# First layer with the expert weights standing in TensorE, last expert kept on chip, and a third home for second-layer weights

## The diff under test

1. The first layer's gate and up products change sides: 128 (or 96) weight columns stand in TensorE, and the 288 rows of an expert (32 + 128 + 128) stream past. The activations come out transposed, so their transposes are gone, and the 32-row block is part of the same products; only its down projection is still done from the unsplit weights.
2. The last expert's results are neither scattered nor read back. Its three blocks' results are split in place, and for each token tile six products with 0/1 matrices (`is_row`) put them in token order, which `add_own` weighs and adds. The pairs of the other seven experts are loaded while the last one runs; `fill` writes finite numbers to the rows of `y_rows` that nobody scatters.
3. In the join, the order of units is new, with value products between the tiles; `gu_lo` of the value weights is now made by VectorE, not GpSimd.
4. Attention's running means are closed in steps 6 and 7 of the next group, the last one by VectorE alone, and the output bias is added by one matmul.
5. The second layer's raw gate/up weights get a third home (`THIRD`), item `i + 4` is asked for at block `i`, and item 1 is split ahead of the layer's routing.

```diff
+    OWN_BANKS, OWN_ORDER = (3, 4, 5, 6, 5, 6, 3, 4), (0, 1, 2, 3, 6, 7, 4, 5)
+    WIDE = 2 * P + SHORT
+    GU_PLACES = (1, 0, 1, THIRD, 0, 1, THIRD, 0)
...
-            def short_halves(b, chunks):
-                ...
-                        mm = pe.matmul(to, rowsT_short[:, c, :], both[:, 2 * c:2 * c + 2, j * P:j * P + width],
-                                       start=c == 0, stop=c == KC - 1, tile_position=(0, j * SHORT))
+            def wide_half(i, up):
+                e, p, width = part_of(i)
+                def weights_of(c, low):
+                    first = (2 * c + up) * H + p * P
+                    return (gu_lo if low else gu_hi)[:, e % 2, first:first + width]
+                def rows_of(c, low):
+                    return (rowsT_lo if low else rowsT_hi)[:, e % 2, c * WIDE:(c + 1) * WIDE]
+                return product(ps[0:width, (UP_BANK if up else GATE_BANK) + i % 2, 0:WIDE], weights_of, rows_of)
...
+            def wide_start(i, before):            # on TensorE
+                wide_pair(i)
+                for b in blocks.plain[0][i + 3:i + 4]:
+                    front(b)
+                for e in table_at(0, i):
+                    table(0, e)
...
+            def own_rows(t):                      # on TensorE
+                ...
+                parts = [(k, low) for k in (2, 0, 1) for low in range(2)]
+                for n, (k, low) in enumerate(parts):
+                    many = SHORT if k == 2 else P
+                    mm = pe.matmul(ps[:, OWN_BANKS[t], :], is_row[0:many, k, t, :], own_results(gu_lo if low else gu_hi, k),
+                                   start=n == 0, stop=n + 1 == len(parts))
+            def add_own(t):                       # on VectorE
+                dve.wait_ge(own_full, OWN_ORDER.index(t) + 1)
+                v.scalar_tensor_tensor(out=x_sb[:, t, :], in0=ps[:, OWN_BANKS[t], :], scalar=own_weight[:, t:t + 1],
+                                       in1=x_sb[:, t, :], op0=ALU.mult, op1=ALU.add).then_inc(x_added, 1)
...
+                        if i == 3 * OWN:          # on SyncE, ahead of the last expert
+                            for n in range(4):
+                                sp.wait_ge(h_out[n], 16 * 2)
+                            load_gu(K_ITEM)
+                            load_pairs(0)
                     else:
-                        if i and i + 2 < NE:
-                            load_gu(GU_BASE[1] + i + 2)
                         if i and i + 1 < NE:
                             load_dn(DN_BASE[1] + i + 1)
+                        if i + 4 < NE:
+                            load_gu(GU_BASE[1] + i + 4)
...
+            sp.wait_ge(outT_ready, GROUPS)
+            load_gu(GU_BASE[1] + 3)
...
-    MAX_STEPS = (2, 2, 3, 3, 3, 3)
-    KEY_STEPS = (1, 4)
+    MAX_STEPS = (3, 2, 3, 3, 3, 2)
+    KEY_STEPS = (1, len(MAX_STEPS))
+    MEAN_STEPS = [(g + 1) * TT + (TT - 2 if g + 2 < GROUPS else 2) for g in range(GROUPS - 1)]
...
-            pool.wait_ge(h_ready, TT + QT)
-            nc.gpsimd.tensor_tensor(x_sb[:, 0:QT, :], x_sb[:, 0:QT, :], bias[:].unsqueeze(1).to_broadcast([P, QT, D]),
-                                    ALU.add).then_inc(bias_added, 1)
-            for c in range(GU_CHUNKS):
-                lower(V_ITEM, ATTN_COLS, c, gu_lo_done)
...
+                    if done < GROUPS:
+                        pe.matmul(bank, ones_f[0:1, 0:1].to_broadcast([1, P]), bias[:], start=True, stop=False)
...
+            split_gu(GU_BASE[1] + 1)              # on VectorE, ahead of the second routing
```

More of the change, by code:

```diff
@@ L78, in __init__ @@
         self.kept = self.plain[-1][-2:]
-        self.uses, self.rows_uses = self.count(whole, self.slot), self.count(order, self.rows_slot)
+        self.own = {b for b in order if b[0:2] == (0, experts - 1)}
+        self.uses, self.rows_uses = self.count(whole, self.slot, self.own), self.count(order, self.rows_slot)
+        self.firsts = len(self.plain[0])
     def short(self, b):
@@ L90, in before, with count @@
         return found
-    def count(self, order, place):
+    def count(self, order, place, left_out=()):
         last, found = {}, {}
         for b in order:
-            last[place[b]] = found[b] = last.get(place[b], 0) + 1
+            last[place[b]] = found[b] = last.get(place[b], 0) + (b not in left_out)
         return found
@@ L198, in macaron_block @@
     first_max = max_units(0)
[L199 to L203, removed]
@@ L340, in macaron_block @@
         with ExitStack() as att:
+            with ExitStack() as late:
+                sb(late, "below_bias", [P, 2 * KC * TOK - D])
+                bias = sb(late, "bias", [1, D])
             hT_hi = sb(att, "hT_hi", [P, KC, TOK], F32R)
@@ L505, in run_blocks, with swept @@
                 most = load_count(engine, NE)
+            def swept(last):
+                with engine.If(most > MOST[m]):
+                    engine.wait_ge(y_copied, blocks.n[last])
+                    for n, b in enumerate(blocks.sweep[m]):
+                        sweep(n, b)
             for i in range(len(plain) + 1):
+                if m == 0 and i == 3 * OWN:
+                    swept(plain[i - 1])
                 before = plain[i - 1] if i else None
@@ L509, in run_blocks @@
                 finish(i, before)
[L510 to L513, removed]
+            if m:
+                swept(plain[-1])
         def per_expert(m):
@@ L753, in run @@
                 def run(i, before):
-                    for b in blocks.plain[m][i + 3:i + 4]:
+                    for b in blocks.plain[m][i + 3:i + 4] if m else blocks.plain[0][i + 6:i + 9] if i % 3 == 0 else []:
                         gather(b)
-                    if m and i + 1 < NE:
+                    if m == 0 and i == 3 * (OWN - 2):
+                        fill()
+                    if m and 0 < i < NE - 1:
                         lower(GU_BASE[1] + i + 1, GU_COLS, 0, gu_first_done)
@@ L982, in finish, with start @@
-            def finish(m):
-                def run(i, before):
-                    _, dn = splits_at(m, i) if i < len(blocks.plain[m]) else (None, None)
-                    if dn:
-                        split_dn(*dn)
-                    if before:
-                        back_y(before)
-                return run
+            def start(i, before):
+                plain = blocks.plain[1]
+                for b in front_in(i, False):
+                    front(b)
+                gu, _ = splits_at(i) if i < len(plain) else (None, None)
+                if gu:
+                    split_gu(gu[0], gu[1][:2])
+                if i < len(plain):
+                    gate(plain[i])
+                if before:
+                    back_acts(before)
+                for b in front_in(i, True):
+                    front(b)
+                if gu and gu[1][2:]:
+                    split_gu(gu[0], gu[1][2:])
@@ new lines, in finish, with fronts @@
+            def finish(i, before):
+                _, dn = splits_at(i) if i < len(blocks.plain[1]) else (None, None)
+                if dn:
+                    split_dn(*dn)
+                if before:
+                    back_y(before)
+            def fronts(plain):
+                split_dn(0, range(DN_CHUNKS))
+                for b in plain[0:3]:
+                    front(b)
+            def wide_start(i, before):
+                if i == len(blocks.plain[0]):
+                    return
+                e, p, _ = part_of(i)
+                if p == 0:
+                    split_gu(e + 1, range(0, 1))
+                for b in blocks.plain[0][i + 2:i + 3] if p else []:
+                    front(b)
+                wide_gate(i)
+                if p == 1 and e:
+                    split_dn(e, range(DN_CHUNKS))
+                elif p != 1:
+                    split_gu(e + 1, range(1 + p // 2, 2 + p // 2))
+                wide_hi(i)
@@ new lines, in wide_finish @@
+            def wide_finish(i, before):
+                if i % HT < HT - 1 or i == len(blocks.plain[0]):
+                    return
+                e = i // HT
+                for b in blocks.plain[0][i + 3:i + 4]:
+                    front(b)
+                split_gu(e + 1, range(GU_CHUNKS - 1, GU_CHUNKS))
+                if e == OWN:
+                    split_gu(K_ITEM)
+                for b in blocks.plain[0][i - 2:i + 1]:
+                    if e < OWN:
+                        back_y(b)
+                    else:
+                        own_hi(b)
@@ L1401, in finish, with start @@
-            def finish(m):
-                def run(i, before):
-                    _, dn = splits_at(m, i) if i < len(blocks.plain[m]) else (None, None)
-                    if dn:
-                        split_dn(*dn)
-                return run
+            def start(i, before):
+                plain = blocks.plain[1]
+                for b in front_in(i, False):
+                    front(b)
+                gu, _ = splits_at(i) if i < len(plain) else (None, None)
```

(77 more changed lines are left out.)

693 lines of the change are left out of this document (405 added, 288 removed).

## The program it belongs to

```python
def ffn(x, gate_up_proj, down_proj, router_w):        # 8 experts, H = 352, D = 512
    h = x.reshape(-1, D)
    probs = softmax(h @ router_w.T)
    vals, idx = top_k(probs, 2); vals = vals / vals.sum(-1, keepdims=True)
    combine[token, idx] += vals
    for gup, dp, cw in experts:
        gate, up = split(h @ gup.T, 2)
        out += cw[:, None] * ((silu(gate) * up) @ dp.T)
def attn(x, w_qkv, w_out, b_out):                     # 16 heads of 32, key blocks of 128
    q, k, v = heads(x @ w_qkv.T)
    for k_j, v_j in blocks:                           # running update, block by block
        s = q @ k_j.T * scale; m_ij = max(s); p = exp(s - m_ij); l_ij = sum(p)
        m_new = max(m, m_ij); alpha, beta = exp(m - m_new), exp(m_ij - m_new)
        l_new = alpha * l + beta * l_ij
        out = alpha * l / l_new * out + beta * l_ij / l_new * (p @ v_j)
    return out @ w_out.T + b_out
x = x + 0.5 * ffn(layernorm(x), ...)
x = x + attn(layernorm(x), ...)
x = x + 0.5 * ffn(layernorm(x), ...)                  # 2 sequences of 1024 tokens
```

## Where the time went without the edit

| what | value |
|---|---|
| time, median of 3 runs | 492.04 us (491.27 to 492.49) |
| the profiled execution's own time | 493.1 us |
| its span, slowest core | 491.3 us (8 cores: 484.5 to 491.3) |
| TensorE busy | 402.2 us, 82% of the span |
| TensorE weight load busy | 316.0 us, 64% |
| VectorE busy | 328.0 us, 67% |
| ScalarE busy | 219.4 us, 45% |
| GpSimd busy | 136.7 us, 28% |
| HBM read, written | 54.17 MB, 9.44 MB |
| costliest line of the chain that ended last | matmuls of the split products, 28% of the span |

### Profiler output for the unedited kernel

One profiled execution on the slowest core, in us unless ns is written; L12 is line 12 of the kernel. 1 busy time (PEld: TensorE's weight loads), 2 busy tenths in 40 slices (PEclk: granted clock), 3 DMA queues, 4 the chain that ended last, 5 costly groups with the idle time before them and its releaser, 6 DMA issues.

```text
span 491.3 us, 7959 instructions; the slowest of 8 cores (484.5 to 491.3 us)
## 1 busy us (share of the span) xinstructions
PE 402.2 (82%) x2892; PEld 316.0 (64%) x2892; DVE 328.0 (67%) x711; ACT 219.4 (45%) x350; POOL 136.7 (28%) x137
## 2 busy tenths in 40 slices
PE   4826999999989992666899998887979777878984
PEld 4524788888888891564787755554545666767872
DVE  3885775665564542699264376977877646998777
ACT  1633554445445434134314426236366026765750
POOL 0005153254243202114010034232355303363310
PEclk9776999999999998579799999999599987997999
DMA  7973564665574222847246222146202012899632
GB/s 212 326 204 79 205 189 162 204 209 191 170 256 149 72 65 100 257 138 134 65 107 183 53 67 62 46 140 183 109 21 88 33 43 65 222 288 297 237 125 84
DMA packets 23490, 71.72 MB, mean 146 GB/s; under 512 B 4958, under 2 KB 7646, under 8 KB 20880
## 3 DMA queue, kind: packets, MB, share of 16 engines
q1 hardware_dynamic: 19232, 59.43, 39.7%
q0 software_dynamic: 4208, 11.66, 8.2%
HBM read 54.17 MB, written 9.44 MB: 129 GB/s over the span
## 4 chain that ended last, share of the span: by engine, by line
PE 50%; DVE 23%; DMA 11%; issue 6%; ACT 6%; POOL 2%; SPq 0%; DVEq 0%; POOLq 0%; ACTq 0%
PE ps L1592 28%; DMA rows<-h_rows,token_row 4%; PE ps L1902 4%; DVE gu_lo L1105 3%; PE ps L1874 3%; PE ps L1731 3%; DMA gu_raw<-w_gu 3%; DMA pair<-y_rows 2%; DVE x_sb L1412 2%; PE ps L1683 2%; DVE block_max L1466 2%; PE ps L1603 2%; DMA x_sb<-x 2%; DVE stats L1131 2%; ACT gu_hi L846 1%
## 5 line engine op out<-in xcount | busy, mean ns | idle before, releaser
L1105 DVE TENSOR_TENSOR gu_lo<-gu_raw,gu_hi 128x704 fp32r<-128x704 f32 (+1 forms) x69 | 68.3, 1024 | 18.0 <-ACT gu_hi L846 17.8
L724 POOL DMA_INDIRECT rows<-h_rows,token_row x31 | 41.0, 1321 | 78.4 <-DVE result_row L1242 61.2
L846 ACT ACTIVATE gu_hi<-gu_raw 128x704 fp32r<-128x704 f32 (+1 forms) x80 | 56.3, 753 | 6.2 <-issue 3.2
L1466 DVE TENSOR_REDUCE block_max<-ps 128x4 f32<-128x512 f32 x64 | 41.9, 687 | 23.1 <-PE ps L1874 22.6
L734 POOL DMA_INDIRECT y_rows<-y_sb,result_row x22 | 23.4, 1062 | 115.0 <-ACT y_sb L929 108.6
L929 ACT ACTIVATE y_sb<-ps 128x512 f32<-128x512 f32 (+1 forms) x32 | 16.6, 517 | 71.8 <-PE ps L1592 52.5
L828 POOL TENSOR_TENSOR x_sb<-x_sb,bias 128x256 f32<-128x256 f32 x28 | 20.6, 734 | 95.1 <-DVE bias L1509 94.0
L1069 ACT ACTIVATE pair<-ps 128x1024 f32<-128x1024 f32 x32 | 32.6, 1022 | 28.8 <-PE ps L1914 28.6
L1592 PE MATMUL ps<-gu_hi,rowsT_hi 128*128 128x352 f32 x192 | 43.9, 351 | 0.9 <-issue 0.9
L1592 PE MATMUL ps<-gu_hi,rowsT_lo 128*128 128x352 f32 x192 | 39.1, 326 | 0.0
L1592 PE MATMUL ps<-gu_lo,rowsT_hi 128*128 128x352 f32 x192 | 39.0, 325 | 0.0
(11 more groups left out here) (177 smaller groups left out, 822.8 us busy)
## 6 DMA issues: line engine op xcount, KB each, us to landing
gu_raw<-w_gu SPq DMA_DIRECT2D x16, 1408.0 KB
dn_raw<-w_dn SPq DMA_DIRECT2D x16, 768.0 KB, 7.5
pair<-y_rows SPq DMA_DIRECT2D x10, 512.0 KB, 4.5
gu_raw<-w_attn SPq DMA_DIRECT2D x4, 1024.0 KB
kst<-kT_hi SPq DMA_DIRECT2D x62, 64.0 KB, 2.0
x_sb<-x SPq DMA_DIRECT2D x4, 512.0 KB, 8.3
kst<-kT_lo SPq DMA_DIRECT2D x31, 64.0 KB, 2.0
h_rows<-h_sb SPq DMA_DIRECT2D x6, 256.0 KB, 7.7
```

The lines of the kernel that those rows point to most:

```text
L724: nc.gpsimd.indirect_dma_start(out=rows[0:rows_of_block, slot, :], out_offset=None, in_=h_rows, in_offset=bass.IndirectOffsetOnAxis(ap=tok ...
L846: nc.scalar.activation(gu_hi[:, j % 2, cols], gu_raw[place][:, cols], ACT.Copy).then_inc(gu_hi_done, 1)
L1105: v.tensor_tensor(gu_lo[:, j % 2, cols], gu_raw[raw_place(j)[0]][:, cols], gu_hi[:, j % 2, cols].bitcast(F32), ALU.subtract).then_inc(gu_l ...
L1466: v.tensor_reduce(block_max[:, q, half * HALF_BLOCKS:(half + 1) * HALF_BLOCKS, h], bank.rearrange("p (j k) -> p j k", k=P), AX.X, ALU.max) ...
```

## On the chip

Run time went down by 3.9%.

The kernel after the change takes 473.62 us (median of 4 runs, 472.44 to 475.49) against 492.26 us beside it: 18.6 us less, a ratio of 0.9613 with a 95% interval of 0.9578 to 0.9647. It is faster. The profiled execution's span fell from 491.3 to 471.2 us. Ratios, and means over the eight cores, leave out runs in which the cores of one die took over 1% longer than those of the other at a lower granted clock, or which were over 1.5% above the fastest.

A forecast was written before the change was run, and what follows sets the result against it. Bounds were taken as TensorE in the first layer, round trip and VectorE in the join, gate/up weight waits in the second layer. Gains of 8, 14, 6 and 1 us sum to 29, giving 463, stated as 464 us; range 454 to 476.

The forecast's parts named there:

- TensorE's work per expert: First layer's experts: 72 products of 288 columns, 9.4 us against 10.7, save about 1.3 us each, some 8 us over eight.
- The feared wait of 3 us at each expert's start: First layer: TensorE waits eight times for last rows and weight chunks; with other losses about 496 us; chance of slower 0.03.
- the join: After the last expert: keeping its results on chip removes the round trip, value products fill gaps; 14 us net.
- the attention steps: Attention: new order and the bias matmul together save 1 us.
- the second layer: Second layer's gate/up weights, 13.26 us wait in the chain: third home and earlier requests move loads into idle stretch; 6 us.

## Looking back

### Why the prediction was right or wrong

The forecast was 464 us, with 454 to 476 as its range; 473.6 us was measured. The direction and the range held, and the centre was 10 us too low. Four terms made up its gain of 29 us; one was right, one was far too large, one too small, and one had the right size by another cause than the one it named. By stretches (medians of eight cores):

**The main cause of the gain: TensorE's work per expert.** The first layer was TensorE's, busy 17.72 of 17.76 us per expert, and putting the weights in the array with 288 rows streaming past was forecast to save 8 us. An expert now takes 16.62 us, and the eight together 136.9 us against 145.0, which is 8.2 us of the 21 that the stretches gained in sum. The profiles show it, in every kernel that has the new products; no run put the old ones back. A product was taken as 0.131 us, and products start 0.132 us apart. The feared wait of 3 us at each expert's start did not come; there is one gap of 1.7 to 2.3 us, ahead of the last expert. What was not in the sum is 1.2 us more before the first expert. It may be that three blocks of rows must now be in before the first product; that was not tried.

**The step that failed: the join.** It was said that keeping the last expert on chip would give 14 us net. It gave 3.9 (84.4 to 80.4 us). Two things went wrong.
- The forecast looked at TensorE and VectorE, and not at SyncE's queue, which issues the copies that put keys and queries in place, one each 0.64 us. Its run of copies starts only when the last pair load is out, and includes a wait of 3.4 us for VectorE's low half of the keys. So a new wait came, 3.8 us in the median, for the keys of group 1, which stood behind the second half of the queries. With that half issued behind those keys, it was gone, the join took 76.9 us and the kernel 469.5. That shows what paced the join's end.
- Even without the gap the join is 76.9 us, so 7.5 us are won and not 14. The sum put 11 us of new products against the saving, so the idle time would have had to shrink by about 25 us, or the other products to run faster. TensorE's idle time in the whole join before was 22.0 us in the median. It fell to 9.2 us, and to 4.7 us without the gap, while TensorE's busy time rose from 63.0 to 71.7 and 72.6 us. It rose by less than 11 us, as the granted clock rose: in the first 30 us of the join it was 0.66 to 0.69 in the median and is now 1.00 on every core.

With half of the new products left out, 5.5 us of TensorE, the join stayed at 81.5 us and the kernel took 475.4. That does not show that TensorE's work is free there: TensorE stood idle for 2.8 us instead, the granted clock behind it was 0.59 to 0.73 for ten us where it had been 1.00, and TensorE was busy only 1.9 us less.

**A term that was too small: the attention steps.** They were given 1 us with the bias matmul, and gained 4.5. TensorE waited there for VectorE's maxima, and the reciprocal (1.74 us) and the three passes of a mean stood between them. The change moved them to steps 6 and 7 of a group and the key unit (the products that make a later group's keys) out of step 4; with the old places put back alone the steps took 105.7 us instead of 100.9 and the kernel 479.0. How much is due to the means and how much to the key unit is open. The trace of before shows where to look: in each of the first two groups of heads one step took 6.5 us, and the step behind it 2.7.

**Right in size, not by the cause named: the second layer.** 6 us were forecast from a third home for the raw weights, on the ground of the 13.26 us that the chain of waits showed for a gate/up load, and 5.6 came. With two homes again that stretch is 105.4 us against 105.3 and 104.1, and with two homes and item 1 split late it is 105.9, where the kernel before had 110.9. So 5.0 of the 5.6 us do not hang on the third home or the early split, and that the size came out is luck. In those 13.26 us before, TensorE had only single gaps of at most 2.2 us, the larger of them behind VectorE; the chain had followed a weight load that released a split, not one that held TensorE that long. Timeline of TensorE, kernel before:

```profile
441.15 0.25 PE L1672 MATMUL ps<-token,at_row 128*128 128x2 bf16 x4 [2.15 <-DVE at_row L1231]
```

Most of the gain stands in the routing, which went from 21.3 us to between 17.3 and 18.5 in all these kernels. There, 28 dummy products ran ahead of the products that count the chosen rows, 5.0 us on the slowest core, and VectorE waited 2.4 us for the counts; now 16 run ahead of them, and from the transposed logits to the count it takes 2.8 to 3.8 us instead of 6.1. The granted clock ahead of the blocks is up too, from 0.82 to between 0.95 and 1.00. Neither was isolated. The early split takes 2.6 us out of the blocks for 1.9 us spent before them.

The Trainium skill, page "Perfetto Trace Analysis", section "Optimization Strategy", advises to find the gaps on the engine that is to be kept busy and to identify the semaphore that each waits on. The traces agree: in the second layer's blocks before, the largest causes of TensorE's gaps were 4.0 us behind a split of activations and 2.5 us behind a mark for the table of rows, and no gap stood behind a weight load.

What stays open: the kernels with two homes take 476.3 and 476.7 us, 5 us more than the unedited kernel run again, and the mean span of their eight cores is 468.8 and 469.5 us against 466.2 and 467.1. The medians of the profiled stretches do not account for all of it. So the third home may be worth more than its profile shows.

### What to carry to other kernels

When a round trip is taken off the path, count the queue that issues the copies as an engine: its instructions times its issue time, from the moment its last wait ends, and the order in which the copies are needed. A term of a sum that promises to remove idle time can be held against the idle time that is there: 14 us net of 11 us of new work asked for more than the join had. A long piece in the chain of waits is a candidate, not a price; look beside it at the idle time of the engine that sets the pace, in that stretch. Where a step repeats, write down its length step by step: a step of 6.5 us followed by one of 2.7 shows where to look. An experiment that leaves work out is read with the granted clock beside it, since the idle time it makes can cost what the work did.

### What the runs showed of the hardware that was not expected

- A small copy within the chip's memory costs SyncE 0.59 to 0.60 us of issue and 0.04 us to the next, and mostly lands 2.0 us after its issue began. Some take 1.0 to 2.1 us to issue. One takes 4.0 to 4.6 us, on all eight cores in both profiles of the change: the second query copy, 1.4 us behind the issue of a 448 KB copy. In the kernel before, where it comes 3.8 us behind that copy, it takes 1.6 to 1.9 us.
- 24 products less in the join gave TensorE 2.6 to 2.8 us of idle time and a granted clock of 0.59 to 0.73 in the ten us behind it on all eight cores, where the kernel with the products had 1.00. Four products of 256 columns took 0.85 us there (start to start), against 0.48 us.
- Ahead of the last expert, where the conditional sweep now stands, TensorE has a gap of 1.7 to 2.3 us on all eight cores that waits for nothing the profile shows. Timeline of TensorE, kernel after, and the first products behind it:

```profile
165.37 1.30 PE L1832 MATMUL ps<-rowsT_hi,gu_hi 128*128 128x288 f32 x4 [2.24 <-issue]
166.47 1.16 PE L1832 MATMUL ps<-rowsT_lo,gu_hi 128*128 128x288 f32 x4
167.43 1.15 PE L1832 MATMUL ps<-rowsT_hi,gu_lo 128*128 128x288 f32 x4
168.39 0.71 PE L1832 MATMUL ps<-rowsT_hi,gu_hi 128*128 128x288 f32 x4
```

  On this core twelve products behind it start 0.24 to 0.28 us apart instead of 0.13, as they do at the lower of the clock's two levels; on some of the other cores the products go on at full speed. That the branch over the sweep makes the gap was not tried.
- At full clock a split product costs nearly in proportion to the columns that stream, whether these are weights or rows: 0.120 us for 256, 0.132 us for 288, 0.16 us for 352, 0.23 us for 512.
